# Routing in a graph-attention and mixture-of-experts kernel: experts chosen from the scaled weights, and the routing products placed between the first expert products

**Profiler page.** The page is one execution under the profiler, slowest core; times in us unless marked ns, Lnnn a source line. Parts: engine busy times, 40 slices in busy tenths (PEclk is TensorE's granted clock), DMA queues, the critical chain, the costliest instruction groups (busy, mean ns, idle before and its releaser), DMA issues.

```text
span 273.2 us, 6998 instructions
## 1 busy us (share of the span) xinstructions
PE 251.9 (92%) x1784; PEld 216.0 (79%) x1785; DVE 186.5 (68%) x825; ACT 204.1 (75%) x658; POOL 195.6 (72%) x288
## 2 busy tenths in 40 slices
PE   8799999999999999997789999999999999999950
PEld 6367676666777777675668999999999999999950
DVE  3557878888888877778844666556656565656666
ACT  2368888888888898877141768888888888888891
POOL 4555787788888888643400545999999999999972
PEclk9999999999999999999957999999999999999995
DMA  5999982000000000000001433344444353545214
GB/s 162 294 290 291 250 254 72 1 0 4 1 0 2 0 1 5 0 2 0 1 1 57 143 117 107 107 145 145 154 153 155 134 163 124 152 148 162 85 39 115
DMA packets 39070, 27.58 MB, mean 101 GB/s; under 512 B 2427, under 2 KB 36566, under 8 KB 39046
## 3 DMA queue, kind: packets, MB, share of 16 engines
q1 hardware_dynamic: 38912, 27.12, 34.3%
q0 software_dynamic: 96, 0.20, 0.2%
q10 hardware_dynamic: 38, 0.01, 0.0%
HBM read 14.90 MB, written 4.23 MB: 70 GB/s over the span
## 4 chain that ended last, share of the span: by engine, by line
PE 65%; ACT 17%; DVE 7%; issue 5%; DMA 2%; POOL 1%; SPq 1%; DVEq 0%; ACTq 0%
ACT prob L460 9%; PE bank_q L1079 6%; PE bank_k L1079 6%; PE bank_p L1079 5%; PE bank_t L1090 5%; PE bank_y L1079 5%; PE bank_v L1090 5%; PE bank_s L1090 5%; PE bank_w L1090 5%; PE bank_q L998 5%; PE bank_k L998 5%; PE bank_y L953 5%; ACT rel L470 4%; PE bank_p L945 3%; PE bank_t L945 3%
## 5 line engine op out<-in xcount | busy, mean ns | idle before, releaser
L353 POOL TENSOR_SCALAR xl_res<-x_res,neg_mean,rstd 128x128 f32<-128x128 f32 x124 | 61.0, 504 | 23.5 <-DVE rstd L639 23.5
L422 POOL TENSOR_TENSOR xl_res<-xl_res,b2bc 128x512 f32<-128x512 f32 x15 | 19.1, 1272 | 18.2 <-DMA b2bc<-bias_scratch 18.2
L566 ACT ACTIVATE xl_res<-xl_res,neg_mr,rstd (+1 forms) x62 | 27.7, 513 | 2.6 <-DVE neg_mr L903 2.6
L363 POOL TENSOR_TENSOR score<-score,neg_mask 128x512 f32<-128x512 f32 x15 | 19.1, 1273 | 14.6 <-DVE score L676 14.6
L558 ACT ACTIVATE hT<-bank_k,w_pick 128x128 f32<-128x128 f32 x64 | 18.2, 368 | 10.2 <-PE bank_k L1079 10.2
L558 ACT ACTIVATE hT<-bank_p,w_pick 128x128 f32<-128x128 f32 x64 | 18.3, 369 | 9.7 <-PE bank_p L1079 9.7
L460 ACT ACTIVATE prob<-score,neg_max 128x128 f32<-128x128 f32 x64 | 25.0, 413 | 0.5 <-DVE neg_max L656 0.5
L558 ACT ACTIVATE hT<-bank_q,w_pick 128x128 f32<-128x128 f32 x64 | 18.3, 372 | 8.3 <-PE bank_q L1079 8.3
L945 PEld LDWEIGHTS bank_t<-ident,xl_res 128*128 128x128 f32 x128 | 14.7, 140 | 11.3 <-POOL xl_res L353 5.3
L953 PEld LDWEIGHTS bank_y<-vw,probT 128*128 128x128 f32 x128 | 16.6, 191 | 8.6 <-issue 6.7
L849 DVE SCALAR_TENSOR_TENSOR xl_res<-bank_v,w_bc,xl_res 128x128 f32<-128x128 f32 x32 | 10.7, 335 | 18.4 <-PE bank_v L1090 18.3
(11 more groups left out here) (141 smaller groups left out, 728.0 us busy)
## 6 DMA issues: line engine op xcount, KB each, us to landing
w_pick<-w_sb SPq DMA_DIRECT2D x62, 129.0 KB, 2.0
x_res<-in_x SPq DMA_DIRECT2D x16, 256.0 KB, 5.6
b2bc<-in_adj SPq DMA_DIRECT2D x16, 256.0 KB, 5.5
b2bc<-bias_scratch SPq DMA_DIRECT2D x15, 256.0 KB, 3.5
out<-x_res SPq DMA_DIRECT2D x15, 256.0 KB, 3.4
w_sb<-in_L_ffn_W SPq DMA_DIRECT2D x1, 1024.0 KB, 6.9
out<-x_res SPq DMA_DIRECT2D x2, 128.0 KB, 1.8
wq_sb<-in_L_gnn_Wq POOLq DMA_DIRECT2D x1, 64.0 KB, 3.8
```

Source lines behind the costliest of these rows:

```text
L353: op = nc.gpsimd.tensor_scalar(graph(xl_res, g * G + j), graph(x_res, g * G + j), neg_mean[:, par, n:n + 1], rstd[:, par, n:n + 1], ALU.ad ...
L566: last = nc.scalar.activation(graph(xl_res, g * G + j), graph(xl_res, g * G + j), ACT.Identity, scale=rstd[:, at, j:j + 1], bias=neg_mr[:, ...
```

**Starting point.**

- time, median of 3 runs: 275.3 us
- the profiled execution, its own time: 275.11 us
- its span in the profile: 273.2 us
- TensorE busy: 251.9 us (92%)
- VectorE busy: 186.5 us (68%)
- ScalarE busy: 204.1 us (75%)
- GpSimd busy: 195.6 us (72%)
- mean granted TensorE clock: 0.969
- share of TensorE in the chain that ended last: 65%

**Task.**

```python
logits = jnp.mean(x, axis=1) @ Wr + br                        # one row for each of 64 graphs
routing_weights = softmax(logits, axis=-1)
capacity = float(math.ceil(N * 1.25 / E))                     # N = 64 * 128 nodes
expected_loads = routing_weights.sum(axis=0) * (N / B)
scale = where(expected_loads > capacity, capacity / expected_loads, 1.0)
routing_weights = softmax(routing_weights * scale, axis=-1)
top_w, top_i = top_k(routing_weights, 2)
top_w = softmax(top_w, axis=-1)
h = gelu(xf @ W1[e] + b1[e])                                  # for each expert e
y = h @ W2[e] + b2[e]
out = layer_norm(sum over the two experts of top_w * y + x)
```

**Modification.** The two largest values are searched in the scaled weights `rt[:, 4]`, before the second softmax, whose order is the same. The capacity scale is folded into fewer VectorE steps, and the sum over graphs takes the reciprocals as left operand of its product. The places are multiplied out in rows (`w1_row`, `w2_row`, one partition for each graph); the first group's places are read straight from these rows, and two DMAs bring the rows into the one-partition tables for the later groups. Group 0's graphs 0 and 1 are copied by VectorE, graphs 2 and 3 by DMA. The products that spread the weights, transpose the dense weights and make the bias rows stand between the first `hidden` and `experts` products; two `keep_busy` calls (WARM[3], WARM[4]) go.

```diff
--- before.py
+++ after.py
@@ -151,9 +151,11 @@
         r1 = sb("r1", [GRAPHS, 16])
         top_at = sb("top_at", [GRAPHS, E], U32)
         picked = sb("picked", [GRAPHS, 2 * TOP])
-        picked_diag = sb("picked_diag", [GRAPHS, 2 * TOP, GRAPHS])
+        picked_diag = sb("picked_diag", [GRAPHS, TOP, GRAPHS])
         w_bc = sb("w_bc", [P, TOP, GRAPHS])
 
+        w1_row = sb("w1_row", [GRAPHS, TOP], I32)
+        w2_row = sb("w2_row", [GRAPHS, TOP], I32)
         w1_at = sb("w1_at", [1, GRAPHS * TOP], I32)
         w2_at = sb("w2_at", [1, GRAPHS * TOP], I32)
         iota_e = sb("iota_e", [GRAPHS, E])
@@ -227,13 +230,18 @@
 
             return tensor[:, bass.ds(b * D, D)]
 
-        def places(engine, table, first, graphs, stride):
-
-            at = table[0:1, bass.ds(first * TOP, graphs * TOP)]
+        def load_places(engine, at, stride):
+
             _, values = nc.values_load_multi_w_load_instructions(
                 at, engines=[engine], min_val=0, max_val=(E - 1) * stride,
                 skip_runtime_bounds_check_because="top-2 of E experts")
             return values
+
+        def places(engine, table, first, graphs, stride):
+            return load_places(engine, table[0:1, bass.ds(first * TOP, graphs * TOP)], stride)
+
+        def row_places(engine, rows, b, stride):
+            return load_places(engine, rows[b:b + 1, 0:TOP], stride)
 
         def by_graph(ap):
             return ap.rearrange("p (g n) -> p g n", g=G)
@@ -317,11 +325,19 @@
                 if live(g):
                     pick(g, G - 1)
 
-            pick(0, G - 1)
+            for j, moved in ((2, first_moved), (G - 1, w1_moved[1])):
+                at = row_places(mybir.EngineType.SP, w1_row, j, W1C)
+                for k in range(TOP):
+                    sp.dma_start(w1_pick[:, j, k, :], w1_sb[:, bass.ds(at[k], W1C)]
+                                 ).then_inc(moved, 16)
+            sp.wait_ge(experts_ready, 2)
+            for table, rows, ready in ((w1_at, w1_row, w1_at_ready), (w2_at, w2_row, w2_at_ready)):
+                sp.dma_start(table.rearrange("p (b k) -> p b k", k=TOP), rows[:, :]).then_inc(ready, 16)
             sp.wait_ge(bias2_ready, 1)
             sp.dma_start(bias2_dram, bias2[:, :]).then_inc(bias2_out, 16)
             sp.wait_ge(bias2_out, 16)
             load_bias2(1, 1)
+            sp.wait_ge(w1_at_ready, 16)
             run_steps(sp, group_step, 1, 6, GROUPS - 2, GROUPS - 1 + STORE_LAG)
             for n in (1, 0):
                 lo = GRAPHS - G + n * G // 2
@@ -434,6 +450,7 @@
                     add(g - 3)
 
             pool.wait_ge(late_w_in, 16 * 5)
+            pool.wait_ge(experts_ready, 3)
             for g in range(GROUPS + 2):
                 group_step(0, g)
 
@@ -538,12 +555,16 @@
             nc.scalar.activation(rt[:, 1, :], rt[:, 0, :], ACT.Exp, bias=r1[:, 0:1],
                                  accum_out=r1[:, 1:2]).then_inc(route_act, 1)
             keep_xlT(GROUPS - 1)
-            act.wait_ge(route_dve, 8)
+            act.wait_ge(route_dve, 7)
+            nc.scalar.activation(r1[:, 3:4], rt[:, 9, 0:1], ACT.Copy, scale=-1.0
+                                 ).then_inc(route_act, 1)
+            act.wait_ge(route_act, 2)
             nc.scalar.activation(rt[:, 5, :], rt[:, 4, :], ACT.Exp, bias=r1[:, 3:4],
-                                 accum_out=r1[:, 4:5]).then_inc(route_act, 1)
-            act.wait_ge(route_dve, 12)
-            nc.scalar.activation(r1[:, 7:8], r1[:, 6:7], ACT.Exp,
-                                 scale=r1[:, 5:6]).then_inc(route_act, 1)
+                                 accum_out=r1[:, 4:5])
+            nc.scalar.activation(r1[:, 6:7], rt[:, 9, 1:2], ACT.Exp, bias=r1[:, 3:4]
+                                 ).then_inc(route_act, 1)
+            act.wait_ge(route_dve, 11)
+            nc.scalar.activation(r1[:, 8:9], r1[:, 7:8], ACT.Exp).then_inc(route_act, 1)
 
             nc.scalar.preload_act_table(ACT.Gelu)
 
@@ -764,50 +785,17 @@
             then(vec.tensor_reduce(columns(0), rt[:, 0, :], AX.X, ALU.max, negate=True))
             dve.wait_ge(route_act, 1)
             then(vec.reciprocal(columns(2), columns(1)))
-            then(vec.tensor_scalar(rt[:, 2, :], rt[:, 1, :], columns(2), None, ALU.mult))
+            then(vec.tensor_scalar(rt[:, 2, :], rt[:, 1, :], columns(2), CAPACITY / NODES,
+                                   ALU.mult, ALU.mult))
             dve.wait_ge(route_pe, 2)
             then(vec.reciprocal(rt[:, 6, :], b_s[0:GRAPHS, E:2 * E]))
-
-            then(vec.tensor_scalar(rt[:, 7, :], rt[:, 6, :], CAPACITY / NODES, 1.0, ALU.mult,
-                                   ALU.min))
-            then(vec.tensor_tensor(rt[:, 4, :], rt[:, 2, :], rt[:, 7, :], ALU.mult))
-            then(vec.tensor_reduce(columns(3), rt[:, 4, :], AX.X, ALU.max, negate=True))
-            dve.wait_ge(route_act, 2)
-            then(vec.max(rt[:, 9, :], rt[:, 5, :]))
-            then(vec.max_index(top_at[:, :], rt[:, 9, :], rt[:, 5, :]), False)
-            then(vec.reciprocal(columns(5), columns(4)), False)
-            then(vec.tensor_tensor(columns(6), rt[:, 9, 1:2], rt[:, 9, 0:1], ALU.subtract))
-            then(vec.tensor_copy(picked[:, TOP:2 * TOP], top_at[:, 0:TOP]))
-            dve.wait_ge(const_ready, 2)
-            dve.wait_ge(ident_ready, 1)
-
-            def diagonal(lo):
-
-                return vec.tensor_tensor(
-                    picked_diag[:, lo:lo + TOP, :], repeat(ident[0:GRAPHS, 0:GRAPHS], TOP),
-                    picked[:, lo:lo + TOP].unsqueeze(2).broadcast_to([GRAPHS, TOP, GRAPHS]),
-                    ALU.mult)
-
-            then(diagonal(TOP), False)
-            dve.wait_ge(route_act, 3)
-            then(vec.tensor_scalar(columns(8), columns(7), 1.0, None, ALU.add))
-            then(vec.reciprocal(picked[:, 0:1], columns(8)))
-            dve.wait_ge(route_pe, 3)
-            for table, stride in ((w1_at, W1C), (w2_at, FC * D)):
-                vec.tensor_scalar(table[:, :].rearrange("p (b k) -> p b k", k=TOP),
-                                  b_w[0:1, 0:TOP * GRAPHS].rearrange("p (k b) -> p b k", k=TOP),
-                                  float(stride), None, ALU.mult).then_inc(experts_ready, 1)
-            then(vec.tensor_tensor(picked[:, 1:2], picked[:, 0:1], columns(7), ALU.mult))
-            then(diagonal(0), False)
-            for k in range(TOP):
-                then(vec.tensor_scalar(rt[:, 10 + k, :], iota_e[:, :], picked[:, TOP + k:TOP + k + 1],
-                                       picked[:, k:k + 1], ALU.is_equal, ALU.mult))
-            then(vec.tensor_tensor(rt[:, 12, :], rt[:, 10, :], rt[:, 11, :], ALU.add), False)
-            dve.wait_ge(route_pe, 4)
-            vec.tensor_copy(w_bc[:, :, :], b_t[:, 0:TOP * GRAPHS]
-                            .rearrange("p (k b) -> p k b", k=TOP)).then_inc(experts_ready, 1)
-            dve.wait_ge(route_pe, 5)
-            vec.tensor_copy(denseT[:, :], b_s[0:E, 0:GRAPHS]).then_inc(route_dve, 1)
+            then(vec.scalar_tensor_tensor(rt[:, 4, :], rt[:, 6, :], NODES / CAPACITY, rt[:, 2, :],
+                                          ALU.min, ALU.mult))
+            then(vec.max(rt[:, 9, :], rt[:, 4, :]))
+            then(vec.max_index(top_at[:, :], rt[:, 9, :], rt[:, 4, :]))
+            for table, stride in ((w1_row, W1C), (w2_row, FC * D)):
+                vec.tensor_scalar(table[:, :], top_at[:, 0:TOP], float(stride), None, ALU.mult
+                                  ).then_inc(experts_ready, 1)
             dve.wait_ge(w1_in, 16)
             dve.wait_ge(cols_ready, 2)
 
@@ -821,15 +809,38 @@
                                     w1_sb[:, bass.ds(at[k], W1C)]
                                     ).then_inc(w1_picked, 1)
 
-            at = pick_places(0, G - 1)
-            pick(0, 0, at)
-            dve.wait_ge(route_pe, 6)
-            vec.tensor_copy(bias2[:, :], b_y[0:GRAPHS, 0:D]).then_inc(bias2_ready, 1)
+            dve.wait_ge(experts_ready, 1)
+            for j in range(2):
+                pick(0, j, row_places(mybir.EngineType.DVE, w1_row, j, W1C))
+            then(vec.tensor_copy(picked[:, TOP:2 * TOP], top_at[:, 0:TOP]), False)
+            dve.wait_ge(route_act, 3)
+            then(vec.reciprocal(columns(5), columns(4)))
+            then(vec.scalar_tensor_tensor(columns(7), columns(6), -1.0, columns(5), ALU.add,
+                                          ALU.mult), False)
+            dve.wait_ge(route_act, 4)
+            then(vec.tensor_scalar(columns(9), columns(8), 1.0, None, ALU.add))
+            then(vec.reciprocal(picked[:, 0:1], columns(9)))
+            then(vec.tensor_tensor(picked[:, 1:2], picked[:, 0:1], columns(8), ALU.mult))
+            dve.wait_ge(const_ready, 2)
+            dve.wait_ge(ident_ready, 1)
+            then(vec.tensor_tensor(
+                picked_diag[:, :, :], repeat(ident[0:GRAPHS, 0:GRAPHS], TOP),
```

(108 more changed lines are left out.)

**Forecast.** TensorE was taken to bound the kernel from its first expert product, so only group 1's start moves the end: -0.3 us from that start plus 1.6 for low clock gave +1.3 us, 276.4 us, range 272.0 to 278.4.

**Effect.** Run time went up by 0.79%.

The changed kernel takes 278.67 us (median of 19 runs, 276.58 to 281.03), the kernel before, over 19 runs as well, 276.40 us. The ratio is 1.0079, with an interval of 1.0053 to 1.0105: 0.8% slower, about 2.2 us. The ratios leave out the few executions that lie over 1.5% above the fastest of the same kernel, so they differ a little from the quotients of the medians. The profiled execution took 278.94 us, its span is 277.1 us against 273.2.

The account below looks back on a forecast made before the run.

Parts of the forecast that it names:

- The first product 5 us earlier: Routing chain: warm-up products end near 141.7 us, so TensorE's first product comes 5 us earlier than 146.74.
- The gain doesn't reach the end, since the fetch waits for the bias rows: Start of group 1: SyncE fetches its first weights only after the bias rows' round trip; 5 us shrink to about 0.3.
- Where the fetch lands: Group 1's first weights: bias store near 148.3 us, fetch near 151.3, landing about 2.3 later, 153.6, against 154.0 before.
- The clock: TensorE after idling some 4 us: one low stretch of about 3.4 us costs two blocks, 1.6 us.
- The time: Whole kernel: -0.3 + 1.6 = +1.3 us, predicted 276.4 us, range 272.0 to 278.4.
- within 1%: Whole kernel's time within 1% of the kernel before, chance 0.63.
- The other side: Group 1's start: its fetch doesn't hold TensorE, most of the 5 us reaches the end, 271.0 us; faster by over 1%: 0.21.
- the rival: Group 1's start: bias rows come earlier or their copy is quick, giving 271.0 us; faster by over 1%: 0.21.

**Why the prediction was right and where it was wrong.**

The main cause of the 2.2 us: SyncE fetches the weights of group 1's first graph only after it has stored the bias rows to DRAM, waited for that store to land and issued their first load, and the change puts the product that makes the bias rows behind the first expert blocks. In the profiled execution TensorE reaches the end of its work at 149.6 us and idles 5.9 us until the fetch has landed at 155.5; the granted clock falls to 0.50 in that stretch and costs another 2.5 us. With that one fetch moved ahead of the bias store the changed kernel takes 272.37 us, a ratio of 0.9867 to the kernel before instead of 1.0079: by the ratios the wait and its clock cost about 5.9 us, and the changed kernel without them is 3.7 us faster than the kernel before. Up to 1.1 of these 3.7 may not be the change's: the kernel before gained about 0.4% when the same fetch was issued between its bias store and the store's landing (ratios 0.9952 and 0.9968 in two timings).

**The first product 5 us earlier: right, a little more.** The places straight from rows and the exponential gone from their path brought it from 146.74 to 140.81 us, 5.9 us. The warm-up products ahead of it took 2.98 us instead of 3.78, as the granted clock rose during them (0.50 until 139 us, 0.66 from 139 to 140, then 1.00). For the same reason the first block took 1.0 us, where the forecast had it at half clock, 1.9.

**The gain doesn't reach the end, since the fetch waits for the bias rows: right.** This was the mechanism that the forecast rested on, and the moved fetch shows it: no gap, at full clock, with the bias store as late as in the changed kernel.

**Where the fetch lands: mis-sized, and this is the step that failed.** The forecast was group 1 at 153.6, ahead of the 154.0 of before; the trace has 155.5, 1.5 us behind. Term by term: the bias store was issued at 147.8, not 148.3 (-0.5). That term came near by luck: TensorE's first product was 0.9 us earlier than forecast, and from it to the store passed 7.0 us and not 6.6, with a first block 0.9 us shorter and things between that the forecast left out (the wait of 0.5 us for the first Gelu, VectorE's copy of the bias rows, 0.3, and longer blocks between the routing products). From store to fetch the forecast took the distance in the kernel before, 3.0 us; it was 4.5 (+1.5), because the store landed after 3.45 us instead of 1.8; in three other traces of the changed order it landed after 2.2 to 2.7, so this term may be smaller in other executions. From the fetch's first issue to TensorE's start it took 2.3 us; it was 3.25 (+0.95), since a fetch is two transfers and the second is issued 0.66 us after the first. In sum +1.9 us. The 2.3 was the time of one transfer, read as that of the pair.

**The clock: right in kind, too small.** One low stretch of 3.4 us was forecast, all of it under work, at 1.6 us. The granted clock was 0.67 from 153 to 154 us, 0.92 from 160 to 161 and 0.50 between, so the low stretch ran from 153.3 to 160.2 us, 6.8 us; its last 4.7 us lay under group 1's blocks and cost 2.5. The trace of the kernel before had both lengths, about 3.4 us (147.0 to 150.4, over the first blocks) and about 6.8 (136.7 to 143.6, by the two windows at its ends; columns: us, then PE, PEld, DVE, ACT and POOL busy, granted clock, DMA share, GB/s):

```profile
136.00:137.00 1.00, 0.89 (x6) 0.61 (x6) 0.31 (x2) 0.27 (x2) 0.00 (x0) 0.87 0.00 0
...
143.00:144.00 1.00, 1.00 (x4) 0.59 (x2) 0.93 (x5) 0.00 (x0) 0.00 (x0) 0.71 0.00 0
```

The forecast took the shorter. With the idle stretch filled by ten useless products the clock stayed at 1.00 and the kernel took 275.28 us, 1.05% less than the changed kernel. The Trainium skill (TensorE: Matmul & The Clock Gate, "What's actually happening") has the clock set by a gate that follows how busy TensorE has lately been, and only two levels seen; the 0.50 and 1.00 of the windows agree.

**The time.** The terms as the trace has them, +1.5 and +2.5, give 4.0 us, the 3.9 between the two profiled spans. The medians differ by only 2.3, since the profiled execution of the kernel before was 1.3 us below its median of 276.40 and that of the changed kernel 0.3 us above its own. The forecast was 1.3 us slower, 276.4 with a range to 278.4; the ratio says 2.2 us. The direction and the verdict of "within 1%" held, and the median lies 0.3 us above the range. About 1.1 us of the miss of 2.3 is the kernel before, 276.4 over 19 runs where the 3 before the forecast had 275.3; the rest is the two terms above. The forecast's own sums are off by up to 0.2 us: its parts give a bias store at 148.1 and not 148.3, group 1 ahead by 0.4 and not 0.3, and 275.3 + 1.3 is 276.6.

**The other side.** A time near 271 was given for the case that the fetch doesn't hold TensorE. With the fetch moved ahead of the bias store it is 272.37, or 0.9867 of the 275.3 us from which the forecast started, 271.6: the price of the rival was about right, its condition didn't hold.

**What to carry to other kernels.**

When a step on one engine is moved later because nobody there needs it soon, look at what stands behind it in the program order of the engine that passes its result on. Here a 32 KB store for the GpSimd's use stood ahead of a fetch that TensorE needed, and moving that one fetch turned 0.8% slower into 1.3% faster. An idle stretch of TensorE is to be priced with the blocks behind it at the low clock: in one traced execution even 2.3 us of idling cost another 1.6. And a transfer in several parts lands with its last part: count from the last issue.

**What the runs showed of the hardware.**

The bias store took 1.8 us to land in all three traces of the kernel before and its variant, and 3.4, 2.7, 2.2 and 2.6 us in the four of the changed kernel and its variants, though it is the same 32 KB. The DMA views of the changed kernel, 148.5 to 149.5 us and then 149.5 to 151.5 us (GB/s in 40 slices, then packets, then queues):

```profile
GB/s 0 0 0 0 0 0 0 0 0 0 0 0 0 0 0 0 0 0 82 102 123 164 819 184 164 83 62 62 21 20 0 0 0 0 0 0 0 0 0 0
...
q1 hardware_dynamic: 75, 0.03, 12.4%
q8 instruction: 1, 0.02, 6.9%
```

```profile
GB/s 0 0 0 0 0 0 0 0 0 0 0 0 0 10 10 10 10 0 0 0 0 0 0 0 0 0 0 0 0 0 0 0 0 0 0 0 0 0 0 0
DMA packets 5, 0.00 MB, mean 1 GB/s; under 512 B 1, under 2 KB 5, under 8 KB 5
```

75 of the store's 80 packets moved by 149.3 us, and among them one packet of instructions of 0.02 MB; the last 5 moved from 150.15 on, and the semaphore came at 151.24. In the kernel before the 80 packets moved within 0.4 us, with no instruction packet near. In the other three traces of the changed kind an instruction packet moved 1 to 1.5 us ahead of the store's. That it delays the store is only argued; no kernel was run to move it, and where it came ahead the store was late by less, 0.4 to 0.9 us.

The Trainium skill (DMA: Bandwidth & Descriptors, "Anatomy of one DMA — SWDGE (gpsimd) path") has the semaphore wait for the last byte's confirmed landing, in a DMA that GpSimd issues. The store here is SyncE's; the 0.9 us from its last packets to its semaphore would fit, and no run tests it.

The low clock also falls on different work in different executions of one kernel: the first expert block took 1.72 us in one trace and 1.16 in another of the kernel before with its fetch moved. Between these two, group 1's start moved by 1.3 us against the first product (7.26 and 5.93), which is one source of the scatter between executions.
